# Row maxima of an attention kernel: a turn and a copy on two engines, or four DMAs of 4-byte pieces

**Trace summary.** How to read it: one execution, slowest core, us unless ns; L and a number is a source line. 1 busy time by engine, 2 the same in 40 slices (tenths; PEclk the granted TensorE clock), 3 DMA queues, 4 the chain that set the end, 5 groups by cost and what they waited for, 6 DMA issues and landing times.

```text
span 184.3 us, 4628 instructions
## 1 busy us (share of the span) xinstructions
PE 170.6 (93%) x1768; PEld 148.1 (80%) x1768; DVE 135.4 (73%) x313; ACT 125.6 (68%) x241; POOL 79.0 (43%) x50
## 2 busy tenths in 40 slices
PE   0999987999999999999999999999999999999993
PEld 0677855977987888797798788878777999999992
DVE  4766978759777876976987687697874487777863
ACT  3359887887887889788788788978879633333410
POOL 0052004664456554466545656447649411111220
PEclk9999999999999999999999999999999999999998
DMA  5994323432552344243154231223100000000003
GB/s 170 362 278 137 99 63 79 115 92 49 126 145 51 100 111 114 52 138 93 43 134 119 81 100 42 48 41 93 44 17 4 0 0 28 32 28 30 4 0 114
DMA packets 10134, 15.56 MB, mean 84 GB/s; under 512 B 1537, under 2 KB 4865, under 8 KB 10113
## 3 DMA queue, kind: packets, MB, share of 16 engines
q1 hardware_dynamic: 10112, 15.28, 30.2%
HBM read 9.96 MB, written 1.05 MB: 60 GB/s over the span
## 4 chain that ended last, share of the span: by engine, by line
PE 66%; DVE 14%; ACT 8%; DMA 6%; issue 3%; SPq 0%; DVEq 0%; ACTq 0%
PE ps_a L712 16%; PE ps_t L712 15%; PE ps_s L712 15%; PE ps_c L712 14%; DVE mx L551 6%; DMA f1w<-w_f_dram 6%; DVE q_hl L544 5%; PE ps_s L789 3%; ACT q_hl L351 2%; DVE m_lo L498 2%; ACT m_hi L340 1%; PE ps_t L815 1%; PE ps_s L815 1%; ACT p_hi L408 1%; PE ps_t L956 1%
## 5 line engine op out<-in xcount | busy, mean ns | idle before, releaser
L316 POOL TENSOR_TENSOR p_lo<-p_f,p_hi 128x1024 f16<-128x1024 f32 x32 | 68.4, 2141 | 54.1 <-ACT p_hi L408 47.1
L551 DVE TENSOR_REDUCE mx<-ps_s 128x2 f32<-128x512 f32 x64 | 43.5, 690 | 8.7 <-PE ps_s L712 6.7
L393 ACT ACTIVATE p_f<-ps_t 128x1024 f32<-128x1024 f32 x32 | 32.7, 1023 | 8.8 <-PE ps_t L712 8.7
L408 ACT ACTIVATE p_hi<-ps_t 128x1024 f16<-128x1024 f32 x32 | 32.7, 1022 | 0.0
L544 DVE TENSOR_TENSOR q_hl<-ps_a,q_hl 64x256 fp32r<-64x256 f32 x64 | 27.1, 423 | 3.3 <-ACT q_hl L351 1.9
L712 PEld LDWEIGHTS ps_c<-v_hi,p_hi 128*128 128x128 f16 x256 | 23.6, 98 | 6.4 <-issue 3.6
L712 PE MATMUL ps_s<-k_hi,q_hl 128*128 128x256 f32 x128 | 26.9, 294 | 1.4 <-DVE m_lo L498 0.3
L351 ACT ACTIVATE q_hl<-ps_a 64x256 fp32r<-64x256 f32 x64 | 24.1, 376 | 5.9 <-PE ps_a L712 5.5
L712 PE MATMUL ps_c<-v_hi,p_hi 128*128 128x65 f16 x256 | 27.0, 196 | 0.2 <-DVE cx L561 0.2
L712 PE MATMUL ps_c<-v_lo,p_hi 128*128 128x64 f16 x256 | 26.7, 193 | 0.0
L712 PE MATMUL ps_c<-v_hi,p_lo 128*128 128x65 f16 x256 | 26.7, 193 | 0.0
(11 more groups left out here) (111 smaller groups left out, 361.6 us busy)
## 6 DMA issues: line engine op xcount, KB each, us to landing
q_hm<-q_hl SPq DMA_DIRECT2D x32, 128.0 KB, 2.3
wo<-w_o_dram SPq DMA_DIRECT2D x8, 320.0 KB, 3.0
f1w<-w_f_dram SPq DMA_DIRECT2D x8, 288.0 KB, 3.0
wq<-w_q_dram SPq DMA_DIRECT2D x8, 256.0 KB, 3.3
out_dram<-y SPq DMA_DIRECT2D x8, 128.0 KB, 1.7
kvr<-kv_rope_dram SPq DMA_DIRECT2D x1, 640.0 KB, 5.2
x_sb<-x_rows_dram SPq DMA_DIRECT2D x2, 256.0 KB, 3.5
wkr<-w_kr_dram SPq DMA_DIRECT2D x8, 64.0 KB, 2.0
```

The source lines that it names most:

```text
L316: nc.gpsimd.tensor_tensor(p_lo[:, b].rearrange("p j h s -> p (j h s)"), p_f32[:, b % 2, :], p_hi[:, b].rearrange("p j h s -> p (j h s)"), ...
L393: nc.scalar.activation(p_f32[:, b % 2, :], scores_t, ACT.Exp)
L408: nc.scalar.activation(p_hi[:, b].rearrange("p j h s -> p (j h s)"), scores_t, ACT.Exp).then_inc(phi_set, 1)
L551: nc.vector.tensor_reduce(mx[:, b, 2 * h:2 * h + 2], ps_s[:, h, :].rearrange("p (c l) -> p c l", c=SC), AX_X, ALU.max).then_inc(max_set, 1)
```

**Starting point.**

| | before |
|---|---|
| median of 3 runs | 186.79 us |
| the profiled execution's own time | 186.31 us |
| its span | 184.3 us |
| PE busy | 170.6 us (93%), 1768 matmuls |
| DVE busy | 135.4 us (73%) |
| ACT busy | 125.6 us (68%) |
| POOL busy | 79.0 us (43%) |
| DMA, hardware queue of SyncE | 10112 packets, 15.28 MB |
| chain that ended last | PE 66%, DVE 14%, ACT 8%, DMA 6%, issue 3% |

**Task.**

```python
scores = jnp.einsum('bhsr,bhlr->bhsl', q_r, k_r)
attn = jax.nn.softmax(scores, axis=-1)
ctx_c = jnp.einsum('bhsl,bld->bhsd', attn, kv_rope)
...
x = x + jnp.tanh(g_xattn[0]) * xattn(_layernorm(x))
x = x + jnp.tanh(g_ffn[0]) * (_layernorm(x) @ (weight * scale_weight[:, None]).T + bias)
```

**Modification.** The transposes on TensorE and the copies on ScalarE go, with `mxt` and their semaphores. Instead, SyncE waits for the maxima themselves and issues four DMAs a step, each of which reads one column of `mx` (4 bytes from each of 128 partitions) and writes 128 consecutive numbers of row 64 of `q_hm`. VectorE now waits, before it writes `mx` of a batch, for the DMAs of the pair before. `scores` waits for the maxima in both halves, where one half had waited for the copy on ScalarE.

```diff
@@ sync @@
             def put_maxima(e_pair, b):
-                wait(sp, mxt_set, 4 * e_pair + b + 1)
-                sp.dma_start(q_hm[DC:DC + 1, b].bitcast(F32).rearrange("o h (c s) -> o (h c) s", c=SC),
-                             mxt[:, b, :].bitcast(F32)).then_inc(mrow_in[b], 16)
+                row = q_hm[DC:DC + 1, b].bitcast(F32)
+                wait(sp, max_set, 2 * (4 * e_pair + b) + 2)
+                for h in range(2):
+                    for c in range(SC):
+                        sp.dma_start(row[:, h, P * c:P * c + P],
+                                     mx[:, b, 2 * h + c:2 * h + c + 1].bitcast(F32)).then_inc(mrow_in[b], 16)
@@ scalar: the copy and its calls @@
-            def maxima_row(p, b):
-                wait(act, mt_done, 4 * p + b + 1)
-                nc.scalar.activation(mxt[:, b, :], ps_s[0:4, 0, 0:P], ACT.Copy).then_inc(mxt_set, 1)
...
-                    if looks_1 and not (isinstance(p, int) and p == NP - 1 and b >= 1):
-                        maxima_row(p + (b + 1) // B, (b + 1) % B)
@@ vector @@
             def maxima(p, b, h, nth):
                 wait(v, s_done, 2 * (4 * p + b) + nth + 1)
+                wait(v, mrow_in[b], 64 * p)
                 nc.vector.tensor_reduce(mx[:, b, 2 * h:2 * h + 2], ...
@@ tensor @@
             def scores(p, b, h):
                 e = 4 * p + b
                 wait(pe, qlo_set, e + 1)
-                if h == 0:
-                    wait(pe, mxt_set, e)
-                else:
-                    wait(pe, max_set, 2 * e)
+                wait(pe, max_set, 2 * e)
...
             def scores_t(p, b):
-                wait(pe, mrow_in[b], 16 * (p + 1))
+                wait(pe, mrow_in[b], 64 * (p + 1))
...
-            def turn_maxima(p, b):
-                wait(pe, max_set, 2 * (4 * p + b) + 2)
-                nc.tensor.transpose(ps_s[0:4, 0, 0:P], mx[:, b, :], ident).then_inc(mt_done, 1)
...
-                    if looks_1 and rows_first(p, b):
-                        turn_maxima(p1, b1)
...
-                    if looks_1 and not rows_first(p, b):
-                        turn_maxima(p1, b1)
```

More of the change, by code:

```diff
@@ L106, in flamingo_kernel @@
         q_hm = sb("q_hm", [DC + 1, B, 2, S], F32R)
-        mx = sb("mx", [P, B, 4])
-        mxt = sb("mxt", [4, B, P], F32R)
+        mx = sb("mx", [P, B, 4], F32R)
         p_f32 = sb("p_f32", [P, 2, 4 * S])
@@ L162, in flamingo_kernel @@
             "xt_done", "f1_done", "f2_done", "f3_done", "nf_done", "k_done", "v_done"))
-        q_done, s_done, st_done, mt_done, pv_done = (sem(n) for n in (
-            "q_done", "s_done", "st_done", "mt_done", "pv_done"))
+        q_done, s_done, st_done, pv_done = (sem(n) for n in (
+            "q_done", "s_done", "st_done", "pv_done"))
         ctt_done, o_done, xt2_done, ffn_done = (sem(n) for n in (
@@ L169, in flamingo_kernel @@
             "xthi_set", "khi_set", "g_set", "mtsb_set", "mhi_set", "nhi_set"))
-        qhi_set, phi_set, mxt_set = (sem(n) for n in ("qhi_set", "phi_set", "mxt_set"))
+        qhi_set, phi_set = (sem(n) for n in ("qhi_set", "phi_set"))
         std_set, std2_set, xna_set = sem("std_set"), sem("std2_set"), sem("xna_set")
@@ L212, in flamingo_kernel @@
         LN_GROUPS = (range(0, 2), range(2, 4), range(4, NT))
-        def rows_first(p, b):
-            return b != 1 and is_at_most(p, NP - 3 if b == 3 else NP - 2)
         block = ctx.enter_context(nc.Block())
@@ L404, in exps @@
                     fold_mt(p + 2)
-                if isinstance(p, int) and p == NP - 1 and b + 2 < B:
-                    maxima_row(p, b + 2)
                 wait(act, pv_done, g - 3)
@@ L430, in _ @@
             fold_mt(1)
-            maxima_row(0, 0)
             normalise(6)
@@ L441, in step @@
                 for b in range(B):
-                    looks_1 = is_at_most(p, NP - 2) or b + 1 < B
-                    if looks_1 and not (isinstance(p, int) and p == NP - 1 and b >= 1):
-                        maxima_row(p + (b + 1) // B, (b + 1) % B)
                     opening = is_opening(p, b)
@@ L865, in _ @@
             fold_2(1)
-            turn_maxima(0, 0)
             sum_values(range(NT // 2, NT)).then_inc(v_done, 1)
@@ L878, in step @@
                 for b in range(B):
-                    looks_1 = is_at_most(p, NP - 2) or b + 1 < B
                     looks_2 = is_at_most(p, NP - 2) or b + 2 < B
-                    p1, b1 = p + (b + 1) // B, (b + 1) % B
                     p2, b2 = p + (b + 2) // B, (b + 2) % B
-                    if looks_1 and rows_first(p, b):
-                        turn_maxima(p1, b1)
                     opening = is_opening(p, b)
@@ L932, in step @@
                     if isinstance(p, int) and p == NP - 1 and b == B - 2:
-                        pe.wait_ge(mxt_set, STEPS)
+                        pe.wait_ge(max_set, 2 * STEPS)
                         turn_context(0, 0, 4)
```

**Forecast.** TensorE was taken to bound the steps, busy for 170.6 of 184.3 us. The sum was 186.8 - 4.8 (turns removed) + 1.3 (new waits) = 183.3 us; the prediction was 183.4 us, range 181 to 190.

**Outcome.** Slower: a run takes 5.5% more time than it did.

| | before | after |
|---|---|---|
| median | 187.03 us (4 runs, 186.30 to 191.79) | 196.69 us (4 runs, 196.37 to 198.46) |
| ratio | | 1.0546, 95% interval 1.0475 to 1.0618 |
| profiled execution, own time and span | 186.31 and 184.3 us | 198.46 and 196.7 us |

The account below looks back on a forecast made before the run.

Parts of the forecast that it names:

- the new waits: TensorE waiting for late rows of maxima: 1.3 us added in the sum, up to 1.6 us in all.
- The removed turns save 0.6 us a pair of heads, 4.8 us in all.: TensorE's chain: each transpose removed saves 0.11 us in streaming, 0.27 us behind the VectorE wait; 4.8 us in eight pairs.
- SyncE is busy for about 3 of 3.8 us a step, which fits.: SyncE's queue: four issues a step in place of one, priced near 0.51 to 0.64 us, still fit the step.
- The other three rows of a pair have a window of about 5 us, which holds them.: Rows other than the tightest: about 5 us from maxima to reader, enough even behind a weight load.
- the 2.3 us assumed: Landing time of a row's last DMA, taken from the query copy; a smaller transfer should take rather less.
- The tightest row just fits or costs 0.2 us a pair.: Row with maxima ending at 89.76 us: lands at 93.7, reader about 93.5; costs up to 1.6 us in all.
- The other side: SyncE issue or DMA engines: slow 4-byte pieces, 8 to 10 us of waits less 4.8, 191 us; chance of slower 0.28.

**Why the prediction was wrong.**

The forecast was 183.4 us, faster; the kernel takes 196.7 us where it took 187.0. The main cause is the number of DMA issues on SyncE, four for the maxima of a step in place of one. With the turns and copies gone and one DMA a step that reads 16 bytes from each of the 128 partitions, the kernel takes 185.66 us against 186.96 (ratio 0.991). With the old kernel's single DMA cut into four of 512 bytes, turns and copies kept, it takes 199.7 us (1.068). The prediction's sum took 4.8 us off for the turns and put 1.3 us on for the new waits; the turns gave 1.6 us, and the new waits came to 8.5. In what follows, a row is the 512 maxima of one step on their way to one partition, and its reader is the first transposed product of that step on TensorE.

- **"The removed turns save 0.6 us a pair of heads, 4.8 us in all." Mis-sized.** With turns and copies gone and one plain DMA in their place the gain was 1.6 us. The prediction charged the duration that the chain of waits books on the turn, 0.11 and 0.27 us. What counts is how much earlier the next product starts: 0.06 us where TensorE streams, and 0.02 us behind the wait, where the next matmul has the same start to pay.
- **"SyncE is busy for about 3 of 3.8 us a step, which fits." This is the step that failed.** That comes out with 0.51 us for each of the four issues, and for the other two with 0.48 and 0.33 us, which is what they take where SyncE has rested. In the full list the first of the four takes 0.48 us and the other three 0.60 each, the query copy 0.60 where it took 0.48, a weight load 0.58 where most took 0.33. With the gaps that makes 3.72 us of the old step's 3.86. Every 10 to 13 us one issue takes 0.6 to 1.3 us more, and with those the list is longer than the steps. SyncE's rest in the steps fell from 82.7 to 21.7 us. Three issues a step that feed nothing, added to the kernel with one DMA for the row, cost 7.8 us. The trace of before had the price of a full list once a pair, where a weight load stands right behind a query copy:

```profile
86.70 0.48 SPq L244 DMA_DIRECT2D q_hm<-q_hl  x1
87.22 0.58 SPq L226 DMA_DIRECT2D wkr<-w_kr_dram  x1
```

- **"The other three rows of a pair have a window of about 5 us, which holds them." The window was right, and it did not hold them.** The row whose maxima were ready at 84.93 us had 5.02 us. It was taken up 0.8 us late, as a query copy and a weight load stood ahead of it, its four issues put the last piece another 1.8 us later, and that piece landed 3.4 us after its issue, not the 2.3 us assumed. TensorE lost 1.04 us. With the weight loads left out the kernel was still at 1.031, though SyncE was free and waiting for the maxima in 20 of 32 steps; so the row's own three issues matter too.
- **"The tightest row just fits or costs 0.2 us a pair." Right place, too small.** In four of the eight pairs it fitted, with a last piece that landed in 2.0 us. In the other four TensorE waited 0.10, 1.05, 0.60 and 1.06 us, 2.8 us in all against the 1.6 us allowed; the three long waits go with landings of 2.7 to 3.4 us.
- **The other side, "4-byte pieces are slow, so that each of the four takes about 1 us in line; 191 us": the right waits, the wrong cause.** The waits before the transposed products came to 8.5 us, within the 8 to 10 us it named. But the pieces are cheap. The DMA queue's share went from 30.2% of 184.3 us to 32.4% of 196.7 us with 18176 packets more; that is 8.1 us of 16 engines, 7 ns a packet. The Trainium skill has the rule in DMA: Bandwidth & Descriptors, section Why small descriptors are slow (HBM only): transfers between two places of SBUF are not subject to the penalty of small pieces. What the trace shows of it is that 7 ns a packet did not matter here, not that a small piece is free.

How it adds up, in the profiled execution: 8.5 us of new waits, about 2.4 us because the matmuls after each of the ten no longer overlap what went before (1.17 in place of 0.93 us in the chain), 2 us at a lower clock, less 1.6 us for the turns, is 11.3 of the 12.4 us by which the span grew.

Two things stay open. Four DMAs in place of one cost 11.9 us (1.0546 less 0.9908, of 187). They come in part from a full list and in part from a late last piece: the three issues that feed nothing cost 7.8 us, and the changed kernel without weight loads is still 7.6 us above the one with one DMA, but in both the row lands later, so these are not two separate prices. And in every run a further issue was also a further transfer. No run issued the extra DMAs from another engine's queue; that it is SyncE's time and not the DMA engines' rests on its list in the traces, on a DMA queue that is busy for a third of the time, and on four pieces of 512 bytes that land in 1.9 us (median).

**What to carry to other kernels.**

Count the DMA issues of a queue a step as work of an engine, and price each as in a full list: here 0.48 to 0.60 us plus a gap of 0.04, with 4-byte pieces, with 512-byte pieces and with 128 KB alike. Ask the landing for its worst case and not its median, once the room left is a few tenths: 2.0 us was usual here, and 3.4 us is what TensorE waited for. Small pieces within SBUF are not the thing to fear, further instructions are: one DMA that gathers 16 bytes from each of 128 partitions, where the order it leaves can be used, did the work of a turn on TensorE and a copy on ScalarE in 0.991 of the time; four DMAs took 1.055. An instruction taken from a pipelined stream saves what the next one starts earlier, not what the profile books on it.

**What the runs showed of the hardware.**

- What an issue takes depends on what stands before it. A weight load takes 0.33 to 0.35 us after a pause and 0.58 right behind a query copy; a query copy takes 0.46 to 0.50 us after a pause, 0.48 right behind a single DMA of the old kernel (at 91.09 us) and 0.60 behind four. Four DMAs of 128 pieces of 4 bytes took SyncE 2.41 us, four of 512 bytes 2.40 us, in both cases with about 0.5 us for the first and 0.6 for the others.
- Every 10 to 13 us one issue of a full list takes 1.2 to 1.9 us (in the changed kernel at 88.17, 100.98 and 112.85 us), also where no small pieces of the maxima are carried. The instruction queue's 14 packets of 16 KB come at about the same rate; by its row it holds a DMA engine for about 1.1 us each (0.5% of 16 times 196.7 us, over 14). The traces put the two together: from 24 to 152 us, all 8 issues over 0.9 us of the changed kernel overlap such a packet in time, and so do all 10 of the old kernel with four DMAs of 512 bytes, all 9 of the changed kernel without weight loads and all 11 of the one with a single DMA for the row and three spare ones. The kernel before has 12 such packets in that stretch and no issue over 0.8 us, so a packet alone does not do it. Landings go the same way. Without weight loads, the 87 pieces of the maxima that met no packet between issue and landing all landed within 2.1 us, and of the 34 that met one 12 took more than 2.6. Six of the ten waits of TensorE before its transposed products in the changed kernel, 6.0 of 8.5 us, are for rows that met one; two more, 1.9 us, are the first two steps. That the packets make the issues and landings long is likely by this, but no run took them away. The Trainium skill says in Runtime: NRT & Kernel Launch, section Instruction fetch mechanics, that engines refill their instruction memory in blocks of 16 KiB by DMA, mostly hidden. That the blocks have this size agrees with the row, 0.23 MB in 14 packets; here they were hidden as long as a row had about 2 us to spare.
- In the profiled execution of the changed kernel TensorE's granted clock was half, 1.2 of 2.4 GHz, from 36 to 42 us. It fell late in the 3 us before, whose mean is 0.88 and in which TensorE was busy for 1.68 us. The kernel before kept a mean of 0.996. The windows of after (length, busy us and instructions by engine, clock, DMA share, GB/s):

```profile
33.00:36.00 3.00, 1.68 (x8) 1.30 (x8) 2.96 (x4) 1.02 (x1) 1.89 (x1) 0.88 0.54 127
36.00:39.00 3.00, 3.00 (x33) 3.00 (x33) 1.21 (x3) 1.19 (x2) 0.17 (x1) 0.50 0.36 70
39.00:42.00 3.00, 3.00 (x12) 2.71 (x12) 1.70 (x5) 0.76 (x2) 1.97 (x1) 0.50 0.29 72
```
